# Eight-row operations in place of four-row operations for the side positions of a depthwise 3x3, and their cut between two stages

**Trace summary.** The page is one execution under the profiler, slowest core; times in us unless marked ns, Lnnn a source line. Parts: engine busy times, 40 slices in busy tenths (PEclk is TensorE's granted clock), DMA queues, the critical chain, the costliest instruction groups (busy, mean ns, idle before and its releaser), DMA issues.

```text
span 1397.5 us, 38410 instructions; the slowest of 8 cores (1390.1 to 1397.5 us)
## 1 busy us (share of the span) xinstructions
PE 1148.9 (82%) x16908; PEld 562.0 (40%) x16954; DVE 1000.3 (72%) x1447; ACT 786.3 (56%) x1218; POOL 270.4 (19%) x135
## 2 busy tenths in 40 slices
PE   1567898989898989898989898989899998657873
PEld 1234353535353535353444444443535353313321
DVE  5235777877787868686868786878777777585843
ACT  0233656565656565666656575656565656336564
POOL 0201313122131313131313131313131310100000
PEclk9989998989899999999989998999989899777996
DMA  3001010101001000100010101010101000178896
GB/s 84 1 3 34 2 33 2 59 2 50 15 32 33 33 32 33 32 33 32 30 36 3 62 3 62 3 62 2 63 3 62 2 33 2 41 169 192 263 268 158
DMA packets 47753, 72.06 MB, mean 52 GB/s; under 512 B 8924, under 2 KB 43364, under 8 KB 43620
## 3 DMA queue, kind: packets, MB, share of 16 engines
q1 hardware_dynamic: 43900, 52.67, 14.2%
q10 hardware_dynamic: 3688, 16.93, 3.0%
HBM read 34.84 MB, written 33.62 MB: 49 GB/s over the span
## 4 chain that ended last, share of the span: by engine, by line
PE 35%; DVE 32%; ACT 9%; POOL 7%; issue 5%; SPq 4%; DMA 2%; another core or an unknown queue 2%; ACTq 1%; DVEq 0%; POOLq 0%
POOL rstd L401 7%; PE ps L608 7%; DVE rows_in L1107 7%; PE ps L679 6%; DVE f L1107 6%; DVE mx L1089 6%; SPq L362 4%; PE ps L587 3%; PE ps L623 3%; ACT rows_in L932 3%; PE ps L546 2%; PE ps L574 2%; PE ps L476 2%; PE ps L552 2%
## 5 line engine op out<-in xcount | busy, mean ns | idle before, releaser
L401 POOL TENSOR_TENSOR rstd<-var,half_neg 128x32 f32<-128x32 f32 x32 | 202.2, 6318 | 912.7 <-DVE var L1068 912.7
L1089 DVE TENSOR_REDUCE mx<-ps 128x8 bf16<-128x512 f32 x256 | 164.1, 682 | 84.9 <-PE ps L552 84.9
L932 ACT ACTIVATE rows_in<-ps,hidden 128x512 f32<-128x512 f32 x256 | 156.5, 692 | 112.8 <-PE ps L679 112.7
L883 ACT ACTIVATE rows_in<-ps 128x512 f32<-128x512 f32 x256 | 132.2, 602 | 136.0 <-PE ps L587 135.8
L822 ACT ACTIVATE rows_in<-ps,vecs,qmask 128x512 f32<-128x512 f32 x128 | 99.6, 778 | 129.7 <-PE ps L518 128.9
L1107 DVE SCALAR_TENSOR_TENSOR f<-x,channels,f 128x1024 f32<-128x1024 f32 x128 | 163.0, 1280 | 11.8 <-ACT f L906 4.8
L1107 DVE SCALAR_TENSOR_TENSOR rows_in<-rows_in,channels 128x1024 f32<-128x1024 f32 x128 | 163.9, 1281 | 8.0 <-DVE rows_in L1107 0.5
L679 PE MATMUL ps<-z,w 64*128 64x512 f32 x512 | 152.7, 721 | 6.1 <-DVE z L1158 6.1
L546 PE MATMUL ps<-bias_g,ident_bf 128*128 128x512 bf16 x256 | 100.5, 420 | 62.5 <-DVE mx L1089 50.6
L608 PE MATMUL ps<-rows_in,v 128*64 128x64 f32 x4096 | 133.5, 223 | 8.3 <-DVE z L1207 6.2
L608 PEld LDWEIGHTS ps<-rows_in,v 128*64 128x64 f32 x4096 | 125.1, 138 | 35.1 <-issue 28.2
(11 more groups left out here) (193 smaller groups left out, 1516.0 us busy)
## 6 DMA issues: line engine op xcount, KB each, us to landing
rows_out<-in_x SPq DMA_DIRECT2D x16, 1024.0 KB, 5.3
out<-rows_out SPq DMA_DIRECT2D x56, 192.0 KB
rows_in<-y_scratch SPq DMA_DIRECT2D x10, 1024.0 KB, 9.7
y_scratch<-f ACTq DMA_DIRECT2D x8, 1024.0 KB, 4.2
y_scratch<-rows_in ACTq DMA_DIRECT2D x7, 1024.0 KB, 4.2
rows_in<-y_scratch SPq DMA_DIRECT2D x3, 896.0 KB, 16.0
rows_in<-y_scratch SPq DMA_DIRECT2D x3, 768.0 KB, 17.0
max_rows<-mx_t SPq DMA_DIRECT2D x128, 4.0 KB, 1.7
```

The source lines that it names most:

```text
L401: return tt(rstd[:], var[:], half_neg[:], ALU.pow).then_inc(S[signal], 1)
L883: actf(prob[:, o % 2, b, :], ps[:, s_bank + b, :], ACT.Exp).then_inc(S["exp_done"], 1)
L932: actf(hid[:, k % 2, j, :], ps[:, f_banks[j], :], ACT.Gelu, bias=b_1[:, j // 2:j // 2 + 1]).then_inc(S["gelu_done"], 1)
L1089: V.tensor_reduce(mx[:].rearrange("p (a c) -> p a c", c=32)[:, 2 * (j % 2):2 * (j % 2) + 2, c0:c0 + 4], ps[:, g_bank + n % 2, :].rearrange ...
```

**Old kernel.**

- median of 3 runs: 1398.8 us (1397.48 to 1400.21)
- profiled execution: 1399.38 us, span of the slowest core 1397.5 us
- spans of the 8 cores: 1390.1 to 1397.5 us, granted clock 0.913 to 0.921
- busy: PE, DVE, ACT, POOL: 1148.9, 1000.3, 786.3, 270.4 us
- chain that ended last: PE 35%, DVE 32%, ACT 9%, POOL 7%
- L1107 DVE side positions, 128x1024: 128 + 128 operations, 1280 ns each
- L1207 DVE transpose, 128x1024: 1245 ns
- L1067, L1214 DVE transposes, 128x512: 712, 711 ns
- L1190 DVE addition of the feed-forward, 128x512: 688 ns

**Reference program.**

```python
# layer 0, x is (8, 64, 256, 256), DIM = 64, windows of 8x8, 4 heads, HID = 256
xn = layernorm(x_hw); q, k, v = xn @ qkv_w + qkv_b          # per 8x8 window
x_hw = x_hw + (softmax(q k^T * scale + bias) v) @ proj_w + proj_b
xn = layernorm(x_hw)
ffn = gelu(xn @ ffn_w1 + ffn_b1) @ ffn_w2 + ffn_w2_b
xc = conv_general_dilated(x_hw, dw_w, padding=1, feature_group_count=64) + dw_b   # depthwise 3x3
x_hw = x_hw + ffn + xc
# layer 1: per-image 3x3 filters made from tanh of the mean over all pixels, applied to x_hw
```

**Change tried.** A side position becomes one operation over all eight rows, so a tile has 8 instead of 16. Six of them stand behind the feed-forward's norm, all ahead of the turn of the next first norm, where 12 half ones stood ahead of it and one behind it. Two stand among the guards of the next tile (one between the first row maxima, one behind the second norm's variance), where one half one and two half ones stood. The first position now needs the whole centre product, and ScalarE makes both halves of it ahead of the GELUs, where it made the second half after the first four GELUs. The last tile keeps its half operations.

```diff
-HALF_TAPS = 2 * len(TAPS)
+TILE_TAPS = len(TAPS)
-CUT = 13
+CUT = 6
...
                 centre_f(0)
-                if not more:
-                    centre_f(1)
+                centre_f(1)
                 for k in range(NCH):
...
                     if more and k == 0:
                         copy_max(g)
-                        centre_f(1)
...
                     if n or t:
-                        dve.wait_ge(S["conv_dve"], HALF_TAPS * t + n)
+                        dve.wait_ge(S["conv_dve"], TILE_TAPS * t + n)
                     if n == 0 and t:
                         dve.wait_ge(S["x1_shift"], t)
                         dve.wait_ge(S["f_shift"], t)
-                    if n in (0, len(TAPS)):
-                        dve.wait_ge(S["f_centre"], 2 * t + 1 + n // len(TAPS))
-                    r0 = HALF * (n // len(TAPS))
-                    conv_tap(TAPS[n % len(TAPS)], HALF, x1_of(t)[:, r0:r0 + HALF + 2, :],
-                             f_of(t)[:, r0:r0 + HALF, :]).then_inc(S["conv_dve"], 1)
+                    if n == 0:
+                        dve.wait_ge(S["f_centre"], 2 * t + 2)
+                    conv_tap(TAPS[n], WS, x1_of(t)[:, 0:WS + 2, :], f_of(t)[:, 0:WS, :]).then_inc(S["conv_dve"], 1)
...
-                late_taps(CUT + 1, HALF_TAPS)
+                late_taps(CUT + 1, TILE_TAPS)
...
-                    taps(0, 3)
-                    add_after(0, 3)
-                    taps(3, 5)
+                    taps(0, 2)
+                    add_after(0, 2)
                     if T + 1 < LAST:
                         variance(first_norm(T + 2), g_bank)
-                    taps(5, 6)
-                    add_after(1, 6)
-                    taps(6, 9)
-                    add_after(2, 9)
-                    taps(9, 12)
-                    add_after(3, 12)
+                    taps(2, 3)
+                    add_after(1, 3)
+                    taps(3, 5)
+                    add_after(2, 5)
+                    taps(5, CUT)
+                    add_after(3, CUT)
                     if T + 1 < LAST:
                         dve.wait_ge(S["rstd_ready"], T + 3)
                         turn_rstd(first_norm(T + 2), 0)
-                    taps(12, CUT)
```

More of the change, by code:

```diff
@@ L854, in finish_y @@
                 if T < TILES:
-                    act.wait_ge(S["conv_dve"], HALF_TAPS * T)
+                    act.wait_ge(S["conv_dve"], TILE_TAPS * T)
                 else:
@@ L889, in _ @@
                         if T >= 2:
-                            act.wait_ge(S["conv_dve"], HALF_TAPS * (T - 1))
+                            act.wait_ge(S["conv_dve"], TILE_TAPS * (T - 1))
                         actf(x1_of(T)[:, 0:2, :], x1_of(T - 1)[:, WS:WS + 2, :], ACT.Copy).then_inc(S["x1_shift"], 1)
@@ L1294, in add_after @@
                     def add_after(k, n):
-                        dve.wait_ge(S["conv_dve"], HALF_TAPS * T + n)
+                        dve.wait_ge(S["conv_dve"], TILE_TAPS * T + n)
                         add_ff(k)
                         n_added[0] += 1
-                    taps(0, 3)
-                    add_after(0, 3)
-                    taps(3, 5)
+                    taps(0, 2)
+                    add_after(0, 2)
                     if T + 1 < LAST:
                         variance(first_norm(T + 2), g_bank)
-                    taps(5, 6)
-                    add_after(1, 6)
-                    taps(6, 9)
-                    add_after(2, 9)
-                    taps(9, 12)
-                    add_after(3, 12)
+                    taps(2, 3)
[4 more added lines that the diff above has]
+                    add_after(3, CUT)
                     if T + 1 < LAST:
```

**Predicted.** It took VectorE among the guards and VectorE with GpSimd behind the feed-forward as the bound: 1.07 - 0.4, about 0.65 us later for each of 15 tiles, 10 us at most, so 1406 us, range 1396 to 1412.

**After the run.** Run time went up by 2.2%.

The changed kernel takes 1429.4 us (median; 1428.3 to 1429.7) against 1399.1 us before on the same chip: ratio 1.0216, 95% interval 1.0198 to 1.0234. It is 30 us slower, and the forecast of 1406 us had not quite a quarter of that. Some executions fall in a slower state, in which the cores of a die show a lower granted clock; the medians and ratios of this document are of the others.

What follows compares the result with a forecast made beforehand.

Steps and rivals of the forecast that it cites:

- the right sign: Whole kernel: the change makes it slower, chance 0.75, against 0.13 for faster and 0.12 for the same.
- The guards' term: Between the guards' first row maxima: the position grows by 1.07 us, nothing waits beside it, the power starts 1.07 us later.
- the stretch behind the power is hidden by it and gives nothing: Behind the start of GpSimd's power among the guards: VectorE's shorter work there is hidden by the power, gain nothing.
- GpSimd alone needs 11.5 us: Feed-forward, from the coming norm's variance to its result: GpSimd alone needs the same 11.5 us as VectorE's work.
- The feed-forward's term: From the feed-forward to the turn: variance 0.5 us earlier, work behind it 11.65 for 11.55 us, turn about 0.4 us earlier.
- The removed position behind the turn: Behind the turn of the coming norm: the position removed there lay beside TensorE's work.
- The way to the other side: Guards' extra microsecond absorbed by waits, feed-forward gives the full 0.5 us or more: about 1391 us; chance of faster 0.13.

Runs made afterwards that it cites:

- the kernels counted in halves: Two runs of the changed kernel with position counters doubled: only the position beside the power halved, 1410.4 us; only the position among the guards halved, 1417.6 us.

**Why the prediction gave the right sign and not quite a quarter of the size.**

The cause of the measured 30 us (1399.1 to 1429.4 us): two whole operations on VectorE stand where the path has no slack. In each tile one, between the row maxima of the guards, lengthens their stretch by 1.07 us, and the other, started 0.17 us ahead of GpSimd's power of the second norm, keeps that power from beginning until it has ended, for another 1.07 us. With the last two positions made and placed as before and everything else of the change kept, the kernel took 1395.0 us, 34 us under the changed one.

The forecast added up to 0.67 us per tile, and a tile grew by 2.20 us. Of the missing 1.53 us the power's hold is 1.07, and a gain forecast for the feed-forward that didn't come is 0.46.

**The guards' term was right.** The forecast said that the side position between the first row maxima grows by 1.07 us and that no wait beside it absorbs that. From the first row maximum to the second norm's variance it was 6.45 us before and 7.52 after. With that position halved and its second half moved beside the power, the stretch was 6.45 again and the time 11.8 us less. It counts in 14 tiles and not in the forecast's 15, as the last tile has no such maxima.

**The step that failed: "the stretch behind the power is hidden by it and gives nothing".** It took GpSimd's power as a fixed 6.42 us, and VectorE's work beside it as free. VectorE's work there did shrink, from 2.67 to 2.35 us, and the power grew from 6.41 to 7.48. From the second norm's variance to the split of the power's result (VectorE's first operation on it) the time went from 6.71 to 7.78 us, 14 x 1.07 = 15 us of the loss. One long operation put there in the kernel before in place of the two half ones, with all else as it was, made the power 7.48 us and the kernel 1418.8 us against 1400.0. Halving that position in the changed kernel made the power 6.41 or 6.42 us and the kernel 1410.4 us. With it kept whole and put behind the row maxima, so that it started 4.72 us into the power, the power took 5.44 us and the kernel 1415.4 us: what counts is the operation in flight when the power starts, and not how much VectorE works beside it. The trace of before had the sign of it: the page's mean of 6318 ns for an operation that took 5.44 us in the first tiles, where no side position stands beside it, says that something holds the others for 0.97 us, and one timeline shows a position of 1.28 us in flight. These are VectorE's and GpSimd's lines of the kernel before:

```profile
643.49 2.67 DVE L1107 SCALAR_TENSOR_TENSOR rows_in<-rows_in,channels 128x1024 f32<-128x1024 f32 x2
```

```profile
643.66 6.41 POOL L401 TENSOR_TENSOR rstd<-var,half_neg 128x32 f32<-128x32 f32 x1 [32.06 <-DVE var L1068]
```

The first of these two half positions ends at about 644.8, 1.1 us behind the power's start, and the power is 0.97 us over 5.44. By the durations, GpSimd got in behind the first half after 1.28 us; one whole operation lets it in after 2.35.

The same step shows in the forecast's remark that GpSimd alone needs 11.5 us from the coming norm's variance to its result. In the first tiles, with no position beside it, the turn follows that variance after 7.4 us; of the other 4.1 us, 0.97 are in the power and 3.1 in three short operations that take 1.26 to 1.31 us instead of 0.25, all held by positions. It didn't harm the time there, because VectorE's own work takes as long.

The Trainium skill, "SBUF — State Buffer", section "Who interferes with whom", says that a DVE (VectorE) instruction with two SBUF inputs contends with a GpSimd instruction that reads SBUF. Its section "Summary: rules for kernel authors" says that the one issued second is then blocked in full until the first has finished. A side position reads two SBUF tensors (the image rows and the sum) and the power reads SBUF too; by that rule the power waits for the rest of the position, 1.11 us before and 2.19 after, and the traces agree with 0.97 and 2.04. By the same rule a position that starts during a power would wait for the power's end. Here this didn't hold: with the position moved behind the row maxima it started 4.72 us into the power and took 2.34 us, and one that started 0.20 us into a power took 2.35. The measurement decides.

**The feed-forward's term failed in the whole, though its two parts come out in size when taken alone.** The forecast had 0.4 us per tile back: the variance of the coming norm 0.5 us earlier, since the centre product no longer stands between the GELUs, and four whole positions with three additions 0.1 us longer than what they replaced. The second part came out: 11.65 to 11.76 us. The first is there when taken alone: with only the centre product moved, the kernel before came down by 0.49 us per tile, a ratio of 0.9952 (0.9916 to 0.9988), though 0.19 of it came between the split and the scaling, where the forecast had nothing. In the changed kernel the same stretches gave 0.26 back and took 0.21 more, 0.05 in all, so that with the 0.11 the term is 0.06 us longer per tile and not 0.4 shorter. Next to the kernel with the last two positions as before, the changed one has 7.24 instead of 6.84 us from the split to the scaling and 14.81 instead of 14.67 behind it, so 0.54 us per tile beyond the two steps of 1.07. In that place TensorE's granted clock differs. One tile of each: of the changed kernel variance to split and split to scaling, then of the one with the last two positions as before split to scaling (stretch, us, busy of PE, PEld, DVE, ACT, POOL, granted clock, DMA share, GB/s):

```profile
659.30:667.10 7.80, 6.17 (x138) 3.88 (x134) 4.95 (x7) 5.27 (x9) 7.48 (x1) 1.00 0.01 2
667.10:674.30 7.20, 3.34 (x37) 1.43 (x38) 4.09 (x10) 4.84 (x6) 0.00 (x0) 0.72 0.01 2
```

```profile
647.70:654.50 6.80, 4.50 (x80) 2.31 (x72) 4.09 (x10) 4.96 (x6) 0.00 (x0) 0.84 0.01 2
```

TensorE runs at its upper level (2.4 GHz) for the first of these stretches and partly at the lower (1.2 GHz) in the others. The other tiles bear this out. In the kernel before, split to scaling is 7.30 or 7.31 us in the eight tiles with a granted clock of 0.50 to 0.54 there, and 6.26 to 6.89 us in the six with 0.74 to 1.00; with only the centre product moved it is 6.88 or 6.89 us at 0.82 to 0.85 in all but the first. So the part of the centre product's gain that lies there goes with TensorE's clock, and the whole change doesn't have it. Why the lower level falls where it does stays open. The longer wait for the power alone doesn't explain it: with one long operation put into the kernel before, that wait was 7.78 us, and split to scaling stayed at 7.05 (7.03 before).

**The removed position behind the turn** gave nothing, as forecast: from the turn to the next guards it is 25.15 to 25.17 us in every kernel here.

**The way to the other side**, in which waits would absorb the guards' extra microsecond, did not occur: the stretch grew by the whole 1.07 us. With that term taken back, by halving that position, the kernel still took 1417.6 us. The range ended at 1412 us because nothing in the sum could make a stretch grow on an engine that the diff doesn't touch.

**What to carry to other kernels.**

Work that is hidden beside another engine's operation is free only if it doesn't delay that operation: ask which instruction of VectorE is in flight when GpSimd starts, and how long it still runs, and compare the same GpSimd instruction across the trace: here one size with three durations was being held in two of them. Longer operations save fixed cost (23 us of VectorE's busy time here) and remove the places in which others get in, so they are worth trying where the engine is the limit and no one waits. Even there they brought nothing here: whole operations in the feed-forward and halves among the guards and ahead of the power came out at 1395.0 us and 71.59 us per tile, 0.4% under the kernel before, and the centre product moved alone at 1394.0 us and 71.57.

**What the runs showed of the hardware that was not expected.**

- GpSimd's power on 128x32 takes 5.44 us alone, 6.41 if a VectorE multiply-add of 1.28 us started 0.17 us before it, and 7.48 if one of 2.35 us did. It is held by the rest of that operation less 0.14 or 0.15 us (0.97 us for 1.11, 2.04 for 2.19).
- Order within some tenths of a microsecond decides it: started 0.20 us ahead of the same position, the power took 5.43 us, and the position kept its 2.35.
- Positions that start later beside a running power cost neither of them anything: one started 4.72 us into a power of 5.44 us took 2.34 us, and in the changed kernel the coming norm's power, with two more positions starting beside it, takes 7.47 us, the second norm's, with none, 7.48.
- GpSimd's short operations are held in the same way. In the feed-forward of the changed kernel one subtraction of 128x32 waits out a whole position, and three others, which start during the additions between positions, take 0.25 us or 0.26 us (shortest, median and longest ns of an instruction, from the instructions on the norm's tile):

```profile
L411 POOL TENSOR_TENSOR rstd<-rstd x16: 252/255/259, 52.6 to 1142.2; 128x32 f32<-128x32 f32 x16
...
L415 POOL TENSOR_TENSOR rstd<-rstd x16: 252/2364/2372, 53.2 to 1142.9; 128x32 f32<-128x32 f32 x16
```

Before, three of them took 1.26 to 1.31 us each, held by half positions. In sum GpSimd's part of this stretch came to nearly the same, 11.18 us before and 11.30 after in one tile of each, and VectorE's own work ends as late, so the power's 1.07 us cost nothing there.
- At still shorter distances the order turns. The short subtraction that starts 0.09 to 0.11 us behind a whole position in the changed kernel is held for 2.37 us, and the position takes 2.35. In the kernels counted in halves a short operation starts 0.03 to 0.05 us behind a position; with one exception in 28 it takes 0.25 us, and the position 2.44.
